# Moving weight conversions, splitting row maxima on GpSimd, joining attention and dense part, and changing idle products and load order in a two-layer kernel

## What was changed

Six edits:

- In the delta rule, ScalarE's conversions of the first three pieces' weights stand after the first taps of pieces 3 and 4 instead of after that of piece 2.
- In the slots without a back part (s = -1, 0, 1), TensorE makes 4 products of zeros after piece 0 and 5 before the last piece, into a bank whose last use they wait for.
- At attention's start the key rows of 12 heads instead of 16 are queued ahead of the first heads' query rows, the rows of heads 0 and 1 have semaphores of their own, three heads' last rows instead of two are queued before the block ends, and 20 idle products stand where 13 stood.
- The split of the row maxima is GpSimd's, in five operations instead of VectorE's four; VectorE's next reduction waits for the first of them alone.
- At attention's end the last group's values go to another bank, its first half stands among the last head's scores, the dense product is accumulated group by group in attention's own order, and the last reciprocal is made in two halves.
- Attention and the dense part with the experts are one block; the experts' later weights are loaded once the last values are multiplied; 19 idle products stand where 21 stood.

```diff
@@ -991,8 +991,6 @@
                     if front:
                         exp_decays(s)
                     first_tap(s, 2)
-                    for i in splits(s)[:3]:
-                        lead_of_piece(i)
                     if back:
                         scale_z(s)
                     if solve:
@@ -1001,6 +999,8 @@
                         copy_zt(s)
                     first_tap(s, 3)
                     first_tap(s, 4)
+                    for i in splits(s)[:3]:
+                        lead_of_piece(i)
                     if solve:
                         copy_level(s, 6)
 
@@ -1572,6 +1572,9 @@
                     if back:
                         meet_state(s)
                     project(s, 0)
+                    if not back:
+                        pe.wait_ge(exp_ready.sem, exp_ready.before(s))
+                        idle(7, 4)
                     if back:
                         solve_y(s)
                         project_gate(s)
@@ -1608,6 +1611,9 @@
                         output(s)
                     if solve:
                         multiply_tx(s, 6)
+                    if not back:
+                        pe.wait_ge(exp_ready.sem, exp_ready.after(s))
+                        idle(7, 5)
                     project(s, PIECES - 1)
...
     def load_rows(self, queue, h, queries, slots):
...
-        queue.dma_start(rows[self.LEAD:, h, slots], parts[r * AD:(r + 1) * AD, :, m, slots]).then_inc(self.loaded[h // self.BATCH], 16)
...
+        queue.dma_start(rows[self.LEAD:, h, slots], parts[r * AD:(r + 1) * AD, :, m, slots]).then_inc(self.loaded[self.batch_of(h)], 16)
+
+    EARLY = 3
+    FIRST_KEYS = 12
...
-    BATCH = 2
-    LOADS = 3 * BATCH
+    def batch_of(self, h):
+
+        return h if h < 2 else 1 + h // 2
+
+    def heads_of(self, batch):
+
+        return sum(self.batch_of(h) == batch for h in range(AH))
...
 
                 sp.wait_ge(copied, 2)
                 sp.wait_ge(lo_taken, 2)
-                for h in range(AH):
+                for h in range(heads.FIRST_KEYS):
                     heads.load_rows(sp, h, False, cols(0))
                 sp.wait_ge(copied, 4)
...
-                idle(7, 13)
+                idle(7, 20)
...
-
-        with nc.Block() as block:
-            @block.sync
-            def _(sp):
-                heads.load_last(sp, range(heads.EARLY, AH))
+        group_bank = lambda g: bank[0] if g == NG - 1 else bank[6]
+        SPLITS = 5
...
+                heads.load_last(sp, range(heads.EARLY, AH // 2))
+                for h in range(heads.FIRST_KEYS, AH):
+                    heads.load_rows(sp, h, False, slice(0, T // 2))
+                heads.load_last(sp, range(AH // 2, AH))
                 experts.load_first(sp)
...
-                    if i == 0 and h % heads.BATCH == 0:
-                        pe.wait_ge(heads.loaded[h // heads.BATCH], 16 * heads.LOADS)
+                    if i == 0:
+                        batch = heads.batch_of(h)
+                        pe.wait_ge(heads.loaded[batch], 16 * 3 * heads.heads_of(batch))
...
                 def turn_max(h, sums):
-                    pe.wait_ge(max_split, 4 * (h + 1))
+                    pe.wait_ge(max_split, SPLITS * (h + 1))
...
                 def times_values(g, kts):
-                    if kts[0] == 0 and g >= 1:
+                    if kts[0] == 0 and g == NG - 1:
+                        pe.wait_ge(maxed, NO * AH - 1)
+                    elif kts[0] == 0 and g >= 1:
                         pe.wait_ge(ot_copied, g)
...
+                            last = nc.tensor.matmul(group_bank(g)[n * STRIP:(n + 1) * STRIP, first * P:OWN], V[:, kt, h, :],
...
+
+                def dense(g):
+
+                    if g == 0:
+                        pe.wait_ge(maxed, NO * AH)
+                    pe.wait_ge(normalised, g + 1)
+                    for j in range(NO):
+                        if g == NG - 1:
+                            pe.wait_ge(normalised, g + j + 1)
+                        last = nc.tensor.matmul(bank[2 + j][:, 0:D], ON[:, g, j * P:(j + 1) * P], experts.Wdn[:, g, :],
+                                                start=(g == 0), stop=(g == NG - 1))
+                        if g == NG - 1:
+                            last.then_inc(d_ready, 1)
 
                 quarter = lambda n: (2 * n, 2 * n + 1)
                 pe.wait_ge(heads.rows_set, 3)
@@ -2335,19 +2366,30 @@
                         score(h + 2, 1)
                     if h + 1 < AH:
                         turn_max(h + 1, max(0, (h - 1) // GROUP - 1))
+                    if h == AH - 1:
+                        break
                     score_t(h, 2)
                     score_t(h, 3)
                     if h >= GROUP:
                         times_values(h // GROUP - 1, quarter(h % GROUP))
                     if h >= 2 * GROUP and h % GROUP == 0:
                         sum_strips(h // GROUP - 2)
+                times_values(NG - 2, quarter(GROUP - 1))
+                score_t(AH - 1, 2)
+                times_values(NG - 1, quarter(0))
+                score_t(AH - 1, 3)
+                times_values(NG - 1, quarter(1))
+                pe.wait_ge(experts.first_loaded, experts.FIRST_LOADED)
+                dense(0)
+                dense(1)
                 sum_strips(NG - 2)
-                for n in range(GROUP):
-                    times_values(NG - 1, quarter(n))
+                times_values(NG - 1, quarter(2))
+                times_values(NG - 1, quarter(3))
+                dense(2)
                 sum_strips(NG - 1)
-
@@ -2370,7 +2412,7 @@
                     act.wait_ge(pv_ready, g + 1)
...
-                    nc.scalar.activation(OT[:, g % 2, :], bank[6][:, 0:OWN], ACT.Copy).then_inc(ot_copied, 1)
+                    nc.scalar.activation(OT[:, g % 2, :], group_bank(g)[:, 0:OWN], ACT.Copy).then_inc(ot_copied, 1)
@@ -2381,33 +2423,19 @@
                     exps(h, 2)
                     if h >= 2 * GROUP and h % GROUP == 0:
                         copy_out(h // GROUP - 2)
+                    if h == AH - 1:
+                        copy_out(NG - 2)
                     exps(h, 3)
-                copy_out(NG - 2)
                 copy_out(NG - 1)
...
                 def row_max(h, i):
                     x = NO * h + i
                     dve.wait_ge(scored, x + 1)
                     if h >= 2:
-                        dve.wait_ge(max_split, 4 * (h - 1))
+                        dve.wait_ge(max_split, SPLITS * (h - 2) + 1)
                     nc.vector.reduce_max(mx[:, h % 2, i:i + 1], PS[:, x % 2 * 2:x % 2 * 2 + 2, :].rearrange("p a n -> p (a n)")[:, 0:KEYS[i]],
                                          axis=AX.X).then_inc(maxed, 1)
...
-                def split_max(h):
-
-                    dve.wait_ge(maxed, NO * (h + 1))
...
-                    nc.vector.tensor_scalar(p[:, 0], m, -1.0, None, ALU.mult).then_inc(max_split, 1)
-                    dve.wait_ge(max_split, 4 * h + 1)
-                    nc.vector.scalar_tensor_tensor(mrest[:], m, -1.0, p[:, 0], ALU.mult, ALU.subtract).then_inc(max_split, 1)
-                    dve.wait_ge(max_split, 4 * h + 2)
-                    nc.vector.tensor_copy(p[:, 1], mrest[:]).then_inc(max_split, 1)
-                    dve.wait_ge(max_split, 4 * h + 3)
-                    nc.vector.tensor_tensor(p[:, 2], mrest[:], p[:, 1], ALU.subtract).then_inc(max_split, 1)
...
+                def normalise_last():
+                    g = NG - 1
+                    dve.wait_ge(sums_ready, g + 1)
+                    dve.wait_ge(normalised, g)
+                    for j in range(NO):
+                        nc.vector.reciprocal(rec[:, j * P:(j + 1) * P], bank[7][:, OWN + j * P:OWN + (j + 1) * P]).then_inc(inverted, 1)
+                    for j in range(NO):
+                        dve.wait_ge(inverted, g + j + 1)
+                        nc.vector.tensor_tensor(ON[:, g, j * P:(j + 1) * P], OT[:, g % 2, j * P:(j + 1) * P], rec[:, j * P:(j + 1) * P],
+                                                ALU.mult).then_inc(normalised, 1)
+
                 for h in range(AH):
                     if h - 3 >= 2 * GROUP and (h - 3) % GROUP == 0:
                         normalise((h - 3) // GROUP - 2)
                     for i in range(NO):
                         row_max(h, i)
+                normalise(NG - 2)
+                normalise_last()
+
+            def on_pool(pool):
+                def split_max(h):
+
+                    pool.wait_ge(maxed, NO * (h + 1))
+                    if h >= 2:
+                        pool.wait_ge(max_turned, h - 1)
+                    m, p = mx[:, h % 2], mp[:, h % 2]
+                    nc.gpsimd.tensor_scalar(mrest[:, 0], m, -1.0, None, ALU.mult).then_inc(max_split, 1)
+                    pool.wait_ge(max_split, SPLITS * h + 1)
+                    nc.gpsimd.tensor_copy(p[:, 0], mrest[:, 0]).then_inc(max_split, 1)
+                    pool.wait_ge(max_split, SPLITS * h + 2)
```

(104 more changed lines are left out.)

## The program it belongs to

```python
# layer 0, attention part
qkv = silu(causal_depthwise_conv(hidden @ W_qkv, conv_w))       # 4 taps
q, k = l2norm(q) * DK ** -0.5, l2norm(k)
beta, g = sigmoid(bb) * 2.0, -exp(A_log) * softplus(a + dt_bias)
def step(S, inp):                                                # over time
    S = S * exp(gt)
    delta = (vt - kt @ S) * bt
    S = S + outer(kt, delta)
    return S, qt @ S
...
# layer 1, attention part
scores = einsum('bhqd,bhkd->bhqk', q, k) * scale                 # q, k with rotary embedding
scores = where(causal, -inf, scores)
attn = softmax(scores, axis=-1)
out = einsum('bhqk,bhkd->bhqd', attn, v)
out = out.transpose(0, 2, 1, 3).reshape(b, s, HIDDEN) @ W_dense + b_dense
...
x = x + layernorm(attention(layernorm(x)))
x = x + layernorm(experts(layernorm(x)))
```

## The kernel as it stood

| what | before |
|---|---|
| median of 2 runs | 1026.63 us (1025.68 to 1027.57) |
| profiled execution | 1023.64 us, span 1021.5 us on the slowest core |
| spans of the 8 cores | 1015.8 to 1021.5 us |
| TensorE (PE) busy | 932.2 us, 91% |
| VectorE (DVE) busy | 687.9 us, 67% |
| ScalarE (ACT) busy | 669.0 us, 65% |
| GpSimd (POOL) busy | 505.5 us, 49% |
| granted TensorE clock, mean of a core | 0.955 to 0.965 |

### One profiled run, no edit

The page is one execution under the profiler, slowest core; times in us unless marked ns, Lnnn a source line. Parts: engine busy times, 40 slices in busy tenths (PEclk is TensorE's granted clock), DMA queues, the critical chain, the costliest instruction groups (busy, mean ns, idle before and its releaser), DMA issues. The chain is left out here.

```text
span 1021.5 us, 28002 instructions; the slowest of 8 cores (1015.8 to 1021.5 us)
## 1 busy us (share of the span) xinstructions
PE 932.2 (91%) x10113; PEld 764.1 (75%) x10150; DVE 687.9 (67%) x1799; ACT 669.0 (65%) x2005; POOL 505.5 (49%) x1410
## 2 busy tenths in 40 slices
PE   7778999999999999999999999999988889898897
PEld 3566887888888788888878888887777675444686
DVE  4766776767766777777777777776453748786444
ACT  2575788788778878777878778787566343565111
POOL 3546557766655776655578656666642441000100
PEclk9977999999999999999999999998798999799899
DMA  6201112111251211125211112421320401660600
GB/s 178 64 13 45 42 37 77 37 37 38 49 126 46 63 37 37 47 41 140 58 37 37 46 42 63 119 58 37 102 77 1 105 1 23 123 166 1 186 1 10
DMA packets 142704, 62.46 MB, mean 61 GB/s; under 512 B 62183, under 2 KB 137511, under 8 KB 142568
## 3 DMA queue, kind: packets, MB, share of 16 engines
q1 hardware_dynamic: 140120, 59.09, 23.6%
q10 hardware_dynamic: 2448, 1.60, 0.6%
HBM read 45.29 MB, written 11.27 MB: 55 GB/s over the span
## 5 line engine op out<-in xcount | busy, mean ns | idle before, releaser
L1075 DVE SCALAR_TENSOR_TENSOR dr_conv<-PS,dr_cw,dr_conv 128x256 f32<-128x256 f32 x576 | 276.8, 481 | 72.9 <-ACT dr_conv L807 62.2
L1340 PE MATMUL PS<-dr_Xh,dr_Wp 128*128 128x260 f32 x768 | 191.8, 312 | 8.0 <-DVE dr_conv L1075 7.9
L1340 PEld LDWEIGHTS PS<-dr_Xh,dr_Wp 128*128 128x128 f32 x768 | 136.3, 195 | 14.2 <-issue 10.0
L637 POOL TENSOR_TENSOR dr_Db<-dr_Db,dr_Dm 32x14 f32<-32x14 f32 (+6 forms) x448 | 114.5, 256 | 35.1
L633 POOL TENSOR_TENSOR dr_Dm<-dr_Db 32x14 f32<-32x14 f32 (+6 forms) x448 | 112.6, 251 | 30.1
L807 ACT ACTIVATE dr_conv<-PS,dr_cw 128x256 f32<-128x256 f32 x192 | 88.2, 475 | 54.1 <-PE PS L1340 50.9
L1340 PE MATMUL PS<-dr_Xl,dr_Wp 128*128 128x260 f32 x384 | 111.4, 290 | 0.0
L621 POOL TENSOR_TENSOR dr_Qsq<-dr_QK 128x512 f32<-128x512 f32 x32 | 33.3, 1041 | 151.1 <-ACT dr_QK L818 144.5
L223 POOL TENSOR_TENSOR n_rstd<-n_rstd,half 128x4 f32<-128x4 f32 (+1 forms) x6 | 5.9, 976 | 165.3 <-DVE n_rstd L168 165.3
L1340 PEld LDWEIGHTS PS<-dr_Xl,dr_Wp 128*128 128x128 f32 x384 | 75.4, 196 | 0.1
L1408 PE MATMUL PS<-dr_QK 128*128 128x256 f32 x256 | 68.8, 415 | 0.0
(11 more groups left out here) (295 smaller groups left out, 2463.7 us busy)
## 6 DMA issues: line engine op xcount, KB each, us to landing
dr_am<-dr_AM SPq DMA_DIRECT2D x32, 256.0 KB, 2.5
dr_Tm<-dr_t SPq DMA_DIRECT2D x32, 256.0 KB, 3.0
dr_Xm<-dr_x SPq DMA_DIRECT2D x32, 256.0 KB, 3.6
ff_W<-in_L_W_qkv SPq DMA_DIRECT2D x18, 256.0 KB, 6.8
he_ks<-he_KX SPq DMA_DIRECT2D x32, 96.0 KB, 2.7
ex_W_rest<-in_w SPq DMA_DIRECT2D x12, 256.0 KB, 5.7
ff_W<-in_L_W_ab SPq DMA_DIRECT2D x8, 256.0 KB, 4.4
ff_W<-in_L_W_o SPq DMA_DIRECT2D x4, 512.0 KB, 8.0
```

The source lines that it names most:

```text
L637: nc.gpsimd.tensor_tensor(D[:, 0:k, k + 1:], D[:, 0:k, k + 1:], prod, ALU.add).then_inc(base_steps.sem, 1)
L1075: nc.vector.scalar_tensor_tensor(out, src[:, 1 + j:1 + j + 2 * P], cw[:, pair // (NC // 2) % 2, kind, u, j:j + 1], out, ALU.mult, ALU.add) ...
L1340: last = nc.tensor.matmul(bank[g % 2][:, 0:n], w[:, k, kind, u * DK:(u + 1) * DK], x[:, k, at:at + n], start=(i == 0), stop=(i == 3 * KD - 1))
```

## A guess before measuring

The kernel was taken as a chain of stages, each costed by itself, with TensorE setting the delta rule's end. Savings of 3 + 2 + 1 + 1 + 2.5 = 9.5 us gave about 1017.5 us, 8 in 10 between 1007 and 1028.

## Timing with the edit

The kernel now needs 1.1% less time.

| what | before | after |
|---|---|---|
| median | 1025.48 us (10 runs) | 1015.61 us (11 runs) |
| ratio after to before | | 0.9893, 95% interval 0.9863 to 0.9922 |
| profiled execution | 1023.64 us, span 1021.5 us | 1018.15 us, span 1016.4 us |
| spans of the 8 cores | 1015.8 to 1021.5 us | 1007.4 to 1016.4 us |

A forecast was written before the change was run, and what follows sets the result against it.

The forecast's parts named there:

- moved weight conversions: Delta rule: conversions go behind ScalarE's scaling of Z, for which products waited 6.4 us in 9 waits; 3 us saved.
- Idle products at the start: Pipeline's start: 27 idle products fill gaps and may raise the clock; VectorE and ScalarE bound the gain: 2 us.
- First heads' loads: Attention's first score: waiting for head 0's key rows alone skips two DMA issues, about 1 us saved.
- Middle of attention: Taking the split off VectorE saves 1 us, as TensorE is exposed almost at once and GpSimd's steps lengthen the way.
- both mechanisms that the prediction named: Middle of attention: freeing VectorE exposes TensorE almost at once; five dependent GpSimd steps lengthen maximum to turned row; 1 us net.
- The strongest objection of the prediction: Attention: GpSimd's chain holds back each of 15 heads by 0.5 us; with idle products adding about 8 us, about 1035 us.
- End of attention: Three of four dense groups run ahead of the last normalisation, group 2's product stands before the last strip sum; 2.5 us saved.

## Review

### Why the prediction was right in the sum and not in all its terms

The forecast was 1017.5 us, within 2% of the time before and 9 us below it, from five savings: 3 us by moving the weight conversions, 2 by idle products at the pipeline's start, 1 by the first heads' loads, 1 in the middle of attention, 2.5 at its end. They add up to 9.5 us, which from the 1026.63 us of before would be 1017.1. Measured were 1015.61 us and a ratio of 0.9893 (0.9863 to 0.9922), 11.0 us less. Direction and size were right; the largest term was mis-sized at half its worth, two were too high, and of the two that were about right one was so for a reason that is only part of it.

**The main cause is the moved weight conversions, 5.5 us.** In six slots of the delta rule ScalarE made three weight conversions (1.05 us together) right before it scaled Z, and TensorE, which sets the pace there, waited 0.9 us for Z each time. Behind the later first taps they hold up nobody. With this edit alone on the kernel before, the six slots were 0.92 us shorter each, the wait for Z fell from 6.4 us in 9 waits to 1.0 us in 3, and the kernel took 0.992 of its time (0.9891 to 0.9948). The prediction named this wait but took only half, 3 us of 6.4, on the ground that not every wait comes from the conversions. The list of waits had the answer: 6.4 us in 9 waits with a longest of 0.9 leaves room for six of 0.9, and six slots convert.

**Idle products at the start: 2 us forecast, nothing in the profiled execution, about 1 us on the mean of more.** They did raise the granted clock between us 52 and 100 on core 2, from 0.68 before to 0.86. But the three slots without a back part took 57.4 us with them and 57.4 before, and with only these products taken out of the changed kernel the slots took 57.6 us and the ratio was 0.9902 (0.9872 to 0.9931) beside 0.9893. Four more kernels with the same code there took 55.1 to 56.9 us, so that the mean is 56.4 us for five traces with the products and 57.5 us for three without. In the first slot TensorE's clock matters little, 15.6 to 15.7 us wholly at the full clock and 15.7 or 15.8 us on half of the cores at 0.80: in the first two slots each engine waits for another, TensorE for VectorE's taps, VectorE for ScalarE's and ScalarE for TensorE's pieces (5.0, 4.4 and 10.6 us on core 2 before, us 53 to 85). In the third slot it does, 21.7 us on the cores at a mean clock of 0.90 or more and 25.2 us on those below 0.82. The prediction bounded the gain for all three slots by the work of the other engines. What it left out is that the products raise the clock of the third slot on some cores only, 16 of 40, and on none in the profiled execution. The Trainium skill, "TensorE: Matmul & The Clock Gate", under "The HAM clock gate", says that the clock has two states, 1.2 and 2.4 GHz, and that recent activity of the engine releases the higher one; the traces agree with that for this stretch, where the granted clock is at each moment half or all of full speed, and show beside it that the released clock is worth 3 us in one slot and 0.5 us or less in another.

**First heads' loads: 1 us forecast.** From the last cast to the first score it went from 2.8 to 1.9 us, 0.9 us. With the loads as before in the changed kernel it was 2.3 us, so the order of the loads accounts for 0.4 us at this place in that run. Whether the other 0.5 us come from the added idle products or from the place of the block's end was not tried.

**Middle of attention: 1 us forecast, 0.2 measured.** VectorE was freed (36.0 to 30.0 of 40 us busy), and the first four heads took 1.1 us less, where values are not yet multiplied. From head 5 on the steps of 3.34, 3.40 and 3.25 us are those of before to the hundredth, and they stay so with the split back on VectorE: TensorE sets them. Head 0 came 0.1 us later, and two heads got longer, from 3.40 to 3.86 and from 3.30 to 3.86 us, since GpSimd's five dependent steps last 1.28 us (912.02 to 913.30) against VectorE's 0.77 for four (884.01 to 884.78). So both mechanisms that the prediction named are there, and they nearly cancel: with only the split put back on VectorE, the first score to head 15 took 56.3 us as it did with it on GpSimd. The strongest objection of the prediction, 0.5 us at each of 15 heads, came true at these two, where VectorE comes late from a normalisation, and ahead of head 0, whose copy stands 4.6 us behind the first score and 4.0 with the split on VectorE. The Trainium skill, "GPSIMD Engine Reference", under "Elementwise — side-by-side cycle accounting", compares one large tensor_tensor on the two engines and puts part of GpSimd's longer time down to two software dispatch hops per instruction; this trace shows the start-to-start distance of such steps on two columns, 0.27 us on GpSimd and 0.20 us on VectorE, and not what it is made of.

**End of attention: 2.5 us forecast, 3.0 measured, and only in part for the reason given.** The prediction said that three of the four groups of the dense product leave the path behind the last normalisation, and that one of them stands in front of the last strip sum. At the full clock the first half holds: from the start of that sum to the last dense sum it is 4.26 us, where it was 7.42. But the sum itself comes 11.25 us behind the last copy of maxima, where it was 9.46, and this is the step that was priced too low. With the whole product held back behind the last normalisation, the core that stayed at the full clock took 15.50 us for the end, as the changed kernel does (15.51). The other seven cores took 17.19 us, for there the 16 products ran at a clock of 0.72 and took 5.38 us instead of 3.69. The kernel before has the same two faces: core 6 at a clock of 0.76 took 5.12 us for the product, and core 7 at the full clock 3.69 us, with 18.3 and 16.9 us for the stretch. So of 3.0 us about 1.4 (16.9 to 15.5) are saved at the full clock, and the rest where the product was caught at the lower one, which the prediction did not count. Of the 1.4 us the kernel with the product held back shows 1.1 in an earlier last strip sum (8.40 us against 9.46) and 0.3 behind it (7.10 against 7.42), where the halved reciprocal and the joined block lie; these two were not divided further. The earlier place of the last values, part of the same edit, costs 1.2 us once the dense groups stand among them: with it undone the stretch took 14.34 us on most cores.

The sum held because errors cancelled: 5.5 for 3, 0 for 2, 0.9 for 1, 0.2 for 1, 3.0 for 2.5, in all 9.6 us for 9.5. With the 1.1 us that the idle products give on the mean it would be 10.7. Two things stay open: the last 1.4 us between the located 9.6 and the timed 11.0, which lie inside the interval, and why the clock of the third slot stays up on some cores and not on others of the same kernel.

### What to carry to other kernels

Where one engine sets the pace, read the list of its waits by their number and their longest: a few waits of the same length name periodic side work (here weight conversions in two of every eight slots) that stands in front of the result, and moving it behind is a saving that can be counted ahead of time. A higher TensorE clock pays only where TensorE's work, not another engine's chain, fills the stretch; busy share at a lower clock overstates it. One trace does not show that such an edit is worth nothing: look at the same stretch in every trace whose code is the same there. Work moved ahead of a serial end (strip sum, reciprocal, product) helps only if it doesn't stand in front of a link of that chain, and two such moves that each help alone can together gain less than one of them.

### What the runs showed of the hardware

- The cores of one execution were at different clocks at the same place: the 16 dense products took 3.69 us at a granted clock of 1.00 on one core and 5.38 us at 0.72 on another of the same run, after the same pause of 2.25 us of TensorE. One core's profile is thus not enough for a stretch of a few us.
- 27 idle products raised the granted clock from about 0.7 to 0.86 in a stretch of 48 us without costing a measurable time (57.4 us for three slots with them, 57.6 without, and 56.4 with them on the mean of five traces).
- The same slot of the pipeline took 21.7 us on 9 cores at a mean granted clock of 0.90 or more and 25.2 us on 24 cores below 0.82, with the same code; another slot took 15.6 to 15.7 us at 1.00 and 16.2 us on the mean of 24 cores at 0.78 to 0.80.
- Away from clock changes the means of a slot over eight cores repeat to 0.02 us between kernels, which resolves 0.1% of the time where the timed ratio, at 0.3% either way, can't.
